# Squares, 16-bit high halves, roots and expert weights of an attention and expert kernel, moved and rearranged between VectorE and ScalarE

## The diff under test

ScalarE now makes the squares of queries and keys, and the high halves of rows, queries and keys; VectorE makes the same for sequence 0 alone, as before. The squares' tile has a ninth element per head that holds HD * eps, so the sum includes it and the scaling by 1/HD moves into constants. The reciprocal root takes one step of third order and one of second order, instead of three of second order. The expert weights of all rows of a group are made at once, after the routing of the group, instead of two columns in each sequence. The comparison with the expert numbers reads the integer index. The padded keys are read from PSUM, without a copy in between. `rotate` and the sums of the queries come one step earlier in VectorE's program.

```diff
-NEWTON = 3 * 3
+ROOT_SCALE = 3.0 / 8.0 * math.sqrt(HD)
...
-        sq = sb("sq", [P, T, QKH * HD])
+        sq = sb("sq", [P, T, QKH, HD + 1])
...
+            def head_squares(b):                        # ScalarE
+                act.wait_ge(misc_evacuated, TURN["proj", b] + 2)
+                act.wait_ge(prep_step, at(b - 1, PREP_STEPS, PREP["SUMS"]))
+                qk = proj[b % PROJ][:, :, 0:QKH * HD].rearrange("p t (h e) -> p t h e", e=HD)
+                nc.scalar.activation(sq[:, :, :, 0:HD], qk, ACT.Square).then_inc(squared, 1)
+
+            def rows_high(n):
+                if n >= XR:
+                    g = GROUP_OF[n - XR]
+                    act.wait_ge(x_scattered[g], 2 * T * SIZES[g] * 16)
+                act.wait_ge(xn_step, at(n, T, T))
+                nc.scalar.activation(xhl[:, n % XR, :, 0:D - 1], xn[pair(n)][:, :, 0:D - 1], ACT.Copy).then_inc(xn_high, 1)
+
+            def heads_high(b):
+                k4 = kf[:].rearrange("p t g (f d) -> p (t g f) d", f=2).unsqueeze(2).to_broadcast([P, T * GF, 2, HALF])
+                kh = kp[:].rearrange("p t a (s z) d -> p (t a) s z d", s=2)[:, :, :, 0, :]
+                n = T * REP * GF
+                q4 = qf[:].rearrange("p t r g (f d) -> p (t r g f) d", f=2).unsqueeze(2).to_broadcast([P, n, 2, HALF])
+                qh = qp[:].rearrange("p t r a s d -> p (t r a) s d")[:, :, 0:2, :]
+                act.wait_ge(prep_step, at(b, PREP_STEPS, PREP["KF"]))
+                act.wait_ge(kT_psum, at(b, 1, 0))
+                nc.scalar.activation(kh, k4, ACT.Copy).then_inc(qk_high, 1)
+                act.wait_ge(prep_step, at(b, PREP_STEPS, PREP["QF"]))
+                act.wait_ge(qT_psum, at(b, 1, 0))
+                nc.scalar.activation(qh, q4, ACT.Copy).then_inc(qk_high, 1)
...
             def seq(b, general):                        # ScalarE
...
                     tiles(b * HALVES + 2 * u - 1)
                     tiles(b * HALVES + 2 * u)
+                    if u == (0 if b > 0 else 3) and b < LAST:
+                        head_squares(b + 1)
+                    for n, at_unit in zip(ROWS[b], (2, 6)):
+                        if u == at_unit:
+                            rows_high(n)
+                    if u == 5 and b < LAST:
+                        heads_high(b + 1)
                     if u == 3 and b < LAST:
                         prep_exps(b + 1)
+                    if u == 3 and b - 1 in COUNT_SLOT:
+                        pair_exps(COUNT_SLOT.index(b - 1))
...
             def xn_split(n):                            # VectorE from here on
-                dve.tensor_copy(high, rows).then_inc(split_step, 1)
-                dve.wait_ge(split_step, at(n, 2, 1))
+                if n == 0:
+                    dve.tensor_copy(high, rows).then_inc(xn_high, 1)
+                dve.wait_ge(xn_high, n + 1)
                 dve.tensor_tensor(low, rows, high, ALU.subtract).then_inc(split_step, 1)
...
+            def pair_gates(g):
+                t0, t1 = T * BATCH0[g], T * BATCH0[g + 1]
+                dve.wait_ge(pair_exp, g + 1)
+                dve.tensor_scalar(wden[:, 0:t1 - t0], eldiff[:, t0:t1], 1.0, None, ALU.add).then_inc(route_step, 1)
+                dve.wait_ge(route_step, at(g, ROUTE_STEPS, ROUTE["GATE_DEN"]))
+                dve.reciprocal(gate[:, 0, t0:t1], wden[:, 0:t1 - t0]).then_inc(route_step, 1)
+                dve.wait_ge(route_step, at(g, ROUTE_STEPS, ROUTE["GATE0"]))
+                dve.tensor_tensor(gate[:, 1, t0:t1], gate[:, 0, t0:t1], eldiff[:, t0:t1], ALU.mult).then_inc(route_step, 1)
...
-                dve.tensor_copy(topf[:], topi[:, :, 0:2]).then_inc(top_step, 1)
...
             def squares(b):
-                dve.tensor_tensor(sq[:], qk, qk, ALU.mult).then_inc(prep_step, 1)
...
+                dve.wait_ge(squared, b + 1)
+                dve.tensor_reduce(ms[:], sq[:].rearrange("p t h e -> p (t h) e"), AX.X, ALU.add).then_inc(prep_step, 1)
...
-                dve.tensor_scalar(ms[:], ms[:], 1.0 / HD, RMS_EPS, ALU.mult, ALU.add).then_inc(prep_step, 1)
...
             def gates(b):
-                dve.tensor_scalar(wden[:], eldiff[:], 1.0, None, ALU.add).then_inc(prep_step, 1)
...
-                dve.reciprocal(gate[:, 0, two], wden[:]).then_inc(prep_step, 1)
...
-                dve.tensor_tensor(gate[:, 1, two], gate[:, 0, two], eldiff[:], ALU.mult).then_inc(prep_step, 1)
...
-            def kT_evacuate(b):
-                dve.wait_ge(kT_psum, at(b, 1, 1))
-                dve.tensor_copy(kT[:], misc16[:, 0:S]).then_inc(misc_evacuated, 1)
...
             def k_padded(b):
+                dve.wait_ge(kT_psum, at(b, 1, 1))
+                k = misc16[:, 0:S].rearrange("p (t a k) -> p t a k", t=T, a=2)
...
             def rows_work(b, k):
                     if k == first:
                         ln_apply(n)
-                    if k == first + 1:
-                        xn_split(n)
                     if k == first + 2:
                         xnT_evacuate(n)
+                    if k == first + 3:
+                        xn_split(n)
...
             def prepare(b, k):
-                if k == 4:
+                if k == (4 if b == 1 else 3):
                     rotate(b)
-                if k == 5:
-                    k_parts(b)
+                    q_sums(b)
                 if k == 6:
-                    q_parts(b)
+                    k_low(b)
+                    q_low(b)
                 if k == 7:
-                    kT_evacuate(b)
+                    k_padded(b)
                     gates(b)
                 if k == 8:
                     qT_evacuate(b)
-                    k_padded(b)
```

More of the change, by code:

```diff
@@ L56 @@
 STAT = steps(STATS=T, VAR_IN=1 + T, VAR=1)
[L57 to L61, removed]
+TOPS = steps(TOP=T, LDIFF=1, INDEX=T, HOT=1)
+PREP = steps(SUMS=1, RMS_GUESS=3, THIRD=4, RMS_INV=3, RG=1, XR=1, ROT=3, KF=1, QF=T, KP=1, QP=1, DEN=1, GATE=1)
+STAT_STEPS, TOP_STEPS, PREP_STEPS = STAT["VAR"], TOPS["HOT"], PREP["GATE"]
 TAIL_STEPS = 1
 SCALES = steps(PEAKS=2, ONES=1, PEAK=1, DIAG=1, BOUND=1, HIDDEN=1, FLOOR=1, EXPONENT=1, UP=2, DOWN=2)
-SETUP = steps(CONSTANT_ONE=2, IOTA=8, BLANK=2, EGATE=1, MHALF=1, NMAX=1, QMUL_K=T, VALUE_ONES=10, ID16=1, IDB=1, NEG=3, GNEG=1,
+SETUP = steps(CONSTANT_ONE=2, IOTA=8, BLANK=2, EGATE=1, MHALF=1, NMAX=1, EPS=1, QMUL_K=T, VALUE_ONES=10, ID16=1, IDB=1, NEG=3, GNEG=1,
               GABS=1, GMAX=1, GSIGN=1, BIG=1, GTINY=1, BIG_INT=1, GAIN=1, QMUL=T, LAM=2, WO_A=1, WO=1, LESS_LAST=1, FM=1)
@@ L139 @@
 ROUTE = steps(UP=1, TILE_COUNT=1, PADDED=1, SCAN1=1, SCAN2=1, SCAN3=1, START=1, SLOT_OF=1, PICKED=1, POS=1, POS_INT=1,
-              COMPARED=1, COUNTED=1, TABLE=1)
-ROUTE_STEPS = ROUTE["TABLE"]
+              COMPARED=1, COUNTED=1, TABLE=1, GATE_DEN=1, GATE0=1, GATE1=1)
+ROUTE_STEPS = ROUTE["GATE1"]
 LAST = NB - 1
@@ L264, in moe_attention_kernel @@
         qT = [sb(f"qT{i}", [P, REP, S], F16) for i in range(2)]
-        kT = sb("kT", [P, S], F16)
         kpad = [sb(f"kpad{i}", [P, T, 4, 64], F16) for i in range(2)]
@@ L272, in moe_attention_kernel @@
         topi = sb("topi", [P, T, 8], U32)
-        topf = sb("topf", [P, T, 2])
         ldiff = sb("ldiff", [P, NB, T])
-        eldiff = sb("eldiff", [P, T])
-        wden = sb("wden", [P, T])
+        eldiff = sb("eldiff", [P, NT])
+        wden = sb("wden", [P, MOST])
         hot = sb("hot", [P, 2, NT, NE], BF16)
@@ L382, in moe_attention_kernel @@
         xn_step = sem("xn_step")
+        squared = sem("squared")
+        xn_high = sem("xn_high")
+        qk_high = sem("qk_high")
         split_step = sem("split_step")
@@ L387, in moe_attention_kernel @@
         prep_exp = sem("prep_exp")
+        pair_exp = sem("pair_exp")
         v_ready = sem("v_ready")
-        k_ready = sem("k_ready")
         xnT_psum = sem("xnT_psum")
@@ L646, in scores @@
                     pe.wait_ge(misc_evacuated, TURN["q_t", b] + 2)
-                    pe.wait_ge(k_ready, at(b, 2, 2))
                 score_unit(b, u, general)
@@ L844, in prep_exps, with pair_exps @@
                 if b > 0:
-                    act.wait_ge(prep_step, at(b - 1, PREP_STEPS, PREP["GATE1"]))
+                    act.wait_ge(prep_step, at(b - 1, PREP_STEPS, PREP["DEN"]))
                 nc.scalar.activation(egate[:, 0:3:2, :], proj[b % PROJ][:, :, D + 2 * KV:D + 3 * KV], ACT.Exp, scale=-1.0)
                 turned = (a.rearrange("p (g f d) -> p g f d", f=2, d=HALF)[:, :, 1, :] for a in (egate[:, 1, :], proj[b % PROJ][:, 0, NPROJ:PW]))
-                nc.scalar.activation(*turned, ACT.Exp, scale=-1.0)
-                nc.scalar.activation(eldiff[:], ldiff[:, b, :], ACT.Exp).then_inc(prep_exp, 1)
+                nc.scalar.activation(*turned, ACT.Exp, scale=-1.0).then_inc(prep_exp, 1)
+            def pair_exps(g):
+                n0, n1 = BATCH0[g], BATCH0[g + 1]
+                act.wait_ge(top_step, at(n1, TOP_STEPS, 0))
```

(96 more changed lines are left out.)

## The computation

```python
xn = _layernorm(x)
x = x + attention(xn) + experts(xn)

# attention, for one sequence
v = v * sigmoid(xn @ Wg.T)
q, k = _rms_norm(q), _rms_norm(k)          # x * rsqrt(mean(x * x) + eps), over a head of 8
q, k = _apply_rotary(q, cos, sin), _apply_rotary(k, cos, sin)
q = q * q_gain
a1 = _causal_attn(q1, k1, v1, scale, mask) # first halves of the heads
a2 = _causal_attn(q2, k2, v2, scale, mask) # second halves
y = concatenate([a1 - lam * a2, a1 + lam * a2]) @ Wo.T

# experts
probs = softmax(xn @ Wg_experts)
top_vals, top_idx = top_k(probs, 2)
top_vals = top_vals / sum(top_vals)
out = sum over the two experts of top_vals * (relu(xn @ W1 + b1) @ W2 + b2)
```

## Where the time went without the edit

| | before |
|---|---|
| median of 3 runs | 860.29 us (858.29 to 862.43) |
| time of the profiled execution | 862.0 us |
| span of the profiled execution | 860.2 us |
| granted TensorE clock, mean | 0.899 |
| TensorE busy | 697.4 us (81%) |
| VectorE busy | 666.1 us (77%), 2582 instructions |
| ScalarE busy | 488.5 us (57%), 894 instructions |
| GpSimd busy | 293.7 us (34%) |
| chain that ended last, by engine | VectorE 41%, TensorE 29%, GpSimd 14%, "issue" 10%, DMA 3%, ScalarE 2% |

### Its profile

The page is one execution under the profiler, slowest core; times in us unless marked ns, Lnnn a source line. Parts: engine busy times, 40 slices in busy tenths (PEclk is TensorE's granted clock), DMA queues, the critical chain, the costliest instruction groups (busy, mean ns, idle before and its releaser), DMA issues.

```text
span 860.2 us, 28626 instructions
## 1 busy us (share of the span) xinstructions
PE 697.4 (81%) x10932; PEld 432.7 (50%) x10932; DVE 666.1 (77%) x2582; ACT 488.5 (57%) x894; POOL 293.7 (34%) x302
## 2 busy tenths in 40 slices
PE   3467588878999998886898889878799999999691
PEld 1233344545655565553564555545455555566340
DVE  5888888878888888884879888856478888877743
ACT  0233525546665565664665556656587777788450
POOL 1400561017300345760022220577264331000774
PEclk9676668999998998997999999989899999999765
DMA  5700046564322343423333333444355544341222
GB/s 155 228 2 1 4 136 203 175 208 154 112 100 96 116 137 117 159 85 134 127 125 112 113 119 108 141 148 151 105 187 169 167 159 149 134 140 63 61 83 61
DMA packets 111589, 106.32 MB, mean 124 GB/s; under 512 B 13252, under 2 KB 86100, under 8 KB 111191
## 3 DMA queue, kind: packets, MB, share of 16 engines
q1 hardware_dynamic: 101960, 87.41, 30.6%
q0 software_dynamic: 8192, 16.79, 6.6%
q10 hardware_dynamic: 1296, 0.23, 0.1%
HBM read 25.34 MB, written 33.04 MB: 68 GB/s over the span
## 4 chain that ended last, share of the span: by engine, by line
DVE 41%; PE 29%; POOL 14%; issue 10%; DMA 3%; ACT 2%; SPq 1%; ACTq 1%; POOLq 0%; DVEq 0%
POOL x_slots L913 9%; PE pvbank L697 7%; POOL yg L928 4%; DVE hl L1303 3%; DVE partial L1295 2%; PE misc L574 2%; PE misc L525 2%; DVE xn L1065 2%; DVE pvs L1268 2%; PE misc L544 2%; DVE rt L1056 2%; DVE rt L1054 2%; PE ybank L730 1%; DVE proj L1142 1%; DVE rinv L1058 1%
## 5 line engine op out<-in xcount | busy, mean ns | idle before, releaser
L817 ACT ACTIVATE probs<-sbank 128x1024 f32<-128x1024 f32 x320 | 326.5, 1022 | 93.6 <-PE sbank L618 33.5
L697 PE MATMUL pvbank<-probs,vw 128*32 128x128 f32 (+1 forms) x6144 | 225.0, 276 | 4.9 <-ACT probs L817 4.8
L928 POOL DMA_INDIRECT yg<-y_slots,pos_i x128 | 124.0, 969 | 170.7 <-DMA y_slots<-y_sb 100.4
L697 PEld LDWEIGHTS pvbank<-probs,vw 128*32 128x32 f32 x6144 | 138.1, 116 | 54.4 <-issue 24.7
L913 POOL DMA_INDIRECT x_slots<-xhl,pos_i x128 | 126.4, 988 | 88.7 <-DVE pos_i L1127 51.2
L827 ACT ACTIVATE y_sb<-ybank,y_scale 128x128 f32<-128x128 f32 x156 | 57.4, 368 | 147.3 <-PE ybank L735 143.4
L900 POOL TENSOR_TENSOR rstd<-vare,mhalf 128x2 f32<-128x2 f32 x32 | 22.4, 703 | 298.7 <-DVE vare L1042 298.0
L1303 DVE SCALAR_TENSOR_TENSOR hl<-hbank,hh 128x256 f16<-128x256 f32 x156 | 65.3, 419 | 57.6 <-ACT hh L832 53.8
L822 ACT ACTIVATE xgT<-ybank 128x256 f16<-128x256 f16 x156 | 60.2, 386 | 44.5 <-PE ybank L707 42.3
L832 ACT ACTIVATE hh<-hbank 128x256 f16<-128x256 f32 x156 | 60.0, 384 | 42.2 <-PE hbank L720 42.2
L718 PE MATMUL hbank<-xgT,wst 128*128 128x128 f16 x312 | 62.7, 225 | 0.0
(11 more groups left out here) (179 smaller groups left out, 1332.7 us busy)
## 6 DMA issues: line engine op xcount, KB each, us to landing
wst<-wpack SPq DMA_DIRECT2D x156, 288.0 KB
xg<-x_slots SPq DMA_DIRECT2D x156, 64.0 KB
y_slots<-y_sb SPq DMA_DIRECT2D x156, 64.0 KB
x_slots<-zeros_h SPq DMA_DIRECT2D x2, 3264.0 KB, 14.4
out_y<-partial SPq DMA_DIRECT2D x32, 128.0 KB
x_slots<-xhl,pos_i POOLq DMA_INDIRECT x128, 2.3
yg<-y_slots,pos_i POOLq DMA_INDIRECT x128
x_slots<-zeros_h SPq DMA_DIRECT2D x1, 1984.0 KB, 12.3
```

Source lines behind the costliest of these rows:

```text
L697: last = pe.matmul(pvbank[32 * r:32 * r + 32, gp, q0:q0 + nq], window, ring[:, c:c + nq], start=(kind == LOW0 and n == 0), stop=(n == 1 an ...
L817: nc.scalar.activation(dst[:], src[:], ACT.Exp).then_inc(probs_ready, 1)
L928: pool.indirect_dma_start(yg[n % YG][:, t, k, :], None, y_slots[g], bass.IndirectOffsetOnAxis(ap=pos_i[:, k, c:c + 1], axis=0))\
```

## Measured

New time over old: 1.0648, so slower.

The changed kernel takes 915.27 us (median of 4 runs, 914.9 to 920.05) against 860.95 us for the kernel before: a ratio of 1.0648, 95% interval 1.0623 to 1.0674. It is 6.5% slower.

The account below looks back on a forecast made before the run. VectorE and TensorE were taken to share the limit, VectorE holding 41% of the chain (353 us). Shrinking that by 14% would save 49 us; half was counted, so 860 - 25 = 835 us, between 817 and 853.

Parts of the forecast that it names:

- The step that failed: Per sequence, about 2.9 us of work leaves VectorE and about 1.7 us goes to ScalarE, busy 57% of the span.
- The rival that was named: In-order ScalarE waits for VectorE between exponentials, costing TensorE 1 us in each of 32 sequences: about 885 us; chance 0.09.
- The reading that VectorE sets the pace early and TensorE in the tile stage: VectorE busy 67.69 of 80 us from 60 to 140, TensorE 74.85 of 80 from 620 to 700; each sets pace.
- The size of VectorE's saving: Squares, high halves, key copy, index cast and six small operations: about 2.9 of VectorE's 20.8 us per sequence, 14%.
- What that saving was worth: VectorE's 41% of the chain (353 us) shrinking by 14% would save 49 us; half counted, 25 us.

## Afterwards

### Why the prediction was wrong

The kernel was forecast to take 835 us, between 817 and 853, and took 915.27.

- **The step that failed** was to cost the change only by what it takes from VectorE and gives to ScalarE. The diff also moves the rotation of queries and keys one step ahead in VectorE's program, and the sums of the queries three, past two short operations that TensorE waits for: the copy of the transposed attention output and the low half of an expert tile's hidden rows. The move was in the diff and had no term in the sum. It is the main cause of the outcome: with only the rotation put back behind these two, the changed kernel took 848.88 us, and the kernel before with only the move ahead took 937.44 us instead of 860.93.
- **How it costs so much.** Nothing is added to any engine. In one sequence TensorE stood idle 2.25 us for the low half, and was then granted half the clock (0.51) for 3.5 us. Over the whole span its wait for low halves rose from 18.6 to 60.3 us, and the same 10932 matmuls were busy 16 us longer.
- **The rival that was named** was ScalarE waiting for VectorE between two exponentials, giving 885 us (its own terms, 860 and 32, make 892). The direction came true by another mechanism: over the whole span ScalarE stood idle for VectorE 7.4 us before its new operations, and with all of them taken back to VectorE the kernel took 930.9 us, slower still.
- **The reading that VectorE sets the pace early and TensorE in the tile stage** is borne out once the rotation is put back: by 140 us that kernel had executed 1023 matmuls, against 977 in the kernel before, and of its 12 us of gain none was made after 625 us. The changed kernel itself does not show it: by 140 us it had executed 977 too, and from 620 to 700 us, where TensorE had been busy 74.85 of 80 us, it got through 1154 instead of 1331. The mistake was in what followed from the reading: a stage bound by TensorE was taken as one where VectorE's changes count for nothing, but there a late hand-over from VectorE is lost time.
- **The size of VectorE's saving** was forecast as 2.9 us per sequence and came to 2.3 (666.1 less 591.8, over 32). A likely part of it: the mean durations of small operations were added up, but neighbours overlap in the timeline (the expert weight's denominator began at 651.58 us, took 0.16, and the next operation began at 651.64).
- **What that saving was worth** was forecast as 25 us, half of its share of the chain. With the rotation put back it was worth 12 us, at 848.88 us. VectorE's idle time before its low halves, nearly all for ScalarE's relu, went from 57.6 to 97.0 us there: this is about half of the 78 us of work that left VectorE, now spent waiting on the same engine. VectorE also waited 15.0 us for the key high halves that ScalarE now makes. What the new hand-overs cost in time by themselves was not tried with the rotation late.

### What to carry to other kernels

Cost the order of a diff as well as its work: for every block that moves in an engine's program, list what it now stands ahead of, and who waits for that. Work for a later stage belongs behind the short operations that feed the busiest engine, even when the engine that does it has time to spare. When only one of two wanted operations is moved out from behind such a block, expect the wait to go on to the other.

### What the runs showed of the hardware that was not expected

An idle stretch of 2.25 us on TensorE was followed by 3.5 us at a granted clock of 0.51, so an idle gap cost more than its own length: with the rotation early, 22.6 of the 65.4 us lost are busy time of the same matmuls. In the kernel before, the same wait was 0.54 us in the same sequence, and the granted clock stayed at 1.00 (window, length, busy us (instructions) of TensorE's matmuls, its weight loads, VectorE, ScalarE and GpSimd, granted clock, DMA share, GB/s):

```profile
644.60:645.20 0.60, 0.06 (x2) 0.00 (x0) 0.60 (x3) 0.41 (x1) 0.51 (x1) 1.00 0.41 127
645.20:648.00 2.80, 2.79 (x44) 2.03 (x48) 2.66 (x10) 1.66 (x4) 2.19 (x3) 1.00 0.57 189
```
